# Epsilon and offset of a layer norm computed by ScalarE instead of VectorE, in a retention block with a mixture of experts

**Profile.** The page is one execution under the profiler, slowest core; times in us unless marked ns, Lnnn a source line. Parts: engine busy times, 40 slices in busy tenths (PEclk is TensorE's granted clock), DMA queues, the critical chain, the costliest instruction groups (busy, mean ns, idle before and its releaser), DMA issues.

```text
span 459.3 us, 8302 instructions
## 1 busy us (share of the span) xinstructions
PE 433.4 (94%) x2340; PEld 326.3 (71%) x2340; DVE 426.8 (93%) x1466; ACT 242.4 (53%) x449; POOL 221.4 (48%) x249
## 2 busy tenths in 40 slices
PE   7898999999999999999999999999999999998780
PEld 7777876777777777777777778777777777764440
DVE  6999899999999999999999999999999999999775
ACT  2234466555556655655655554665565565555431
POOL 3573212645545445544344534444344534667793
PEclk9899989999999999999999999999999999999887
DMA  8900000000000000000000000000000000001002
GB/s 234 255 1 1 3 0 0 2 0 2 2 1 2 0 1 1 1 3 0 0 2 1 1 1 1 2 0 2 1 1 1 1 2 0 1 24 47 24 23 69
DMA packets 13500, 8.23 MB, mean 18 GB/s; under 512 B 608, under 2 KB 13456, under 8 KB 13456
## 3 DMA queue, kind: packets, MB, share of 16 engines
q1 hardware_dynamic: 13376, 7.68, 5.8%
q10 hardware_dynamic: 80, 0.02, 0.0%
HBM read 5.60 MB, written 2.10 MB: 17 GB/s over the span
## 4 chain that ended last, share of the span: by engine, by line
PE 63%; DVE 22%; issue 6%; SPq 5%; POOL 3%; ACT 1%; DMA 1%; DVEq 0%; ACTq 0%; POOLq 0%
PE bank L268 7%; PE bank L272 7%; PE bank L269 7%; PE pair L330 5%; PE bank L347 4%; PE bank L437 4%; PE pair L353 4%; PE bank L403 4%; PE bank L441 4%; PE bank L337 4%; PE pair L355 3%; PE bank L379 2%; PE bank L276 2%; DVE prod L1057 2%; PE pair L276 2%
## 5 line engine op out<-in xcount | busy, mean ns | idle before, releaser
L1261 POOL TENSOR_TENSOR sum_four<-prod 128x512 f32<-128x512 f32 x32 | 41.0, 1280 | 64.8 <-DVE prod L1057 45.7
L1221 POOL TENSOR_TENSOR gn_r<-gn_v,minus_half 128x1 f32<-128x1 f32 x32 | 17.6, 548 | 112.0 <-DVE gn_v L999 112.0
L709 ACT ACTIVATE va<-bank,ln_off,ln_r 128x128 f32<-128x128 f32 x128 | 48.2, 459 | 31.2 <-DVE ln_off L1049 31.1
L1245 POOL TENSOR_TENSOR y_part<-y,y_part 128x512 fp32r<-128x512 f32 x32 | 40.6, 1270 | 35.1 <-ACT y_part L683 34.9
L353 PEld LDWEIGHTS pair<-va,scores 128*128 128x128 f32 x256 | 43.3, 191 | 17.1 <-issue 14.3
L353 PE MATMUL pair<-va,scores 128*128 128x129 f32 x256 | 49.2, 274 | 0.0
L659 ACT ACTIVATE a_in<-bank,params 128x512 f32<-128x512 f32 x32 | 22.0, 689 | 50.8 <-PE bank L272 50.8
L1057 DVE TENSOR_TENSOR prod<-bank,route 128x512 f32<-128x512 f32 x64 | 42.0, 682 | 0.7 <-PE bank L272 0.7
L683 ACT CAST y_part<-y 128x512 fp32r<-128x512 f32 x32 | 19.8, 618 | 42.0 <-PE bank L272 37.1
L355 PE MATMUL pair<-past,gt 128*128 128x129 f32 x192 | 37.1, 275 | 0.0
L268 PE MATMUL bank<-expert_w,xn 128*128 128x512 f32 x64 | 36.5, 570 | 0.0
(11 more groups left out here) (173 smaller groups left out, 1242.3 us busy)
## 6 DMA issues: line engine op xcount, KB each, us to landing
x_in<-in_L_attn_x_dram SPq DMA_DIRECT2D x8, 256.0 KB, 5.4
out_dram<-x_in SPq DMA_DIRECT2D x8, 256.0 KB, 2.4
wf<-in_L_attn_Wf_dram SPq DMA_DIRECT2D x2, 512.0 KB, 6.6
kqv<-in_L_attn_Wkqv_dram SPq DMA_DIRECT2D x1, 576.0 KB, 6.2
gelu<-in_L_ffn_We_dram SPq DMA_DIRECT2D x1, 512.0 KB, 8.3
wm<-in_L_attn_Wm_dram SPq DMA_DIRECT2D x1, 384.0 KB, 6.5
wm<-in_L_attn_Wm_dram SPq DMA_DIRECT2D x1, 256.0 KB, 4.7
zt<-in_L_ffn_be_dram SPq DMA_DIRECT2D x16, 4.0 KB
```

The lines of the kernel that those rows point to most:

```text
L709: last = act.activation(va[:, n % NB, c, 0:D], Z_BANK[:, c * P:(c + 1) * P], ACT.Identity, bias=ln_off[:, i, c:c + 1], scale=ln_r[:, i, c: ...
L1245: pool.tensor_tensor(y_part[:, 1, :], y[:, n % 2, :], y_part[:, 0, :].bitcast(F32), ALU.subtract).then_inc(y_rest, 1)
L1261: pool.tensor_tensor(sum_four[:, :, :], prod[:, 0:4, :], prod[:, 4:8, :], ALU.add).then_inc(four_set, 1)
```

**Old kernel.**

- time, median of 3 runs: 460.93 us (459.84 to 461.45)
- the profiled execution: 461.07 us, of which the span of its instructions is 459.3 us
- mean granted TensorE clock: 0.978
- TensorE busy: 433.4 us, 94%
- VectorE busy: 426.8 us, 93%
- ScalarE busy: 242.4 us, 53%
- GpSimd busy: 221.4 us, 48%
- chain that ended last: TensorE 63%, VectorE 22%, the rest issue, queues, GpSimd, ScalarE

**Reference program.**

```python
r = _retention(h, wk)                       # causal scores, row sums clipped, times v
a, gate = jnp.split(r @ w1 + b1, 2, axis=-1)
m = a * jax.nn.silu(gate) @ w2 + b2
y = _groupnorm1(m, gg, gb) + h              # one mean and variance a sequence
f = jax.nn.gelu(y @ wf1 + bf1_, approximate=False) @ wf2 + bf2_
h = _layernorm(f + y, lg, lb)               # (z - mean) / sqrt(var + 1e-5) * g + b, a token
```

**Change tried.** The epsilon is added by an activation on ScalarE (`norm_veps`), in the slot after `set_gelu_a`, with the constant in a new tile `epsilon` as bias. The offset is formed on ScalarE as well, at the head of `set_v`, which then waits for it. VectorE keeps `ln_mr`, and waits before it that the offset of the item two back has been read from the same buffer; its wait for `v_set` goes. GpSimd's steps are as before.

```diff
+        epsilon = sb("epsilon", P, 1)
...
+            def norm_veps(n):
+                act.wait_ge(ln_aggr, n + 1)
+                act.activation(ln_v[:, n % 2, :], ln_mv[:, n % 2, :, 1], ACT.Identity, bias=epsilon[:, :]).then_inc(ln_veps, 1)
+
             def set_v(n):
                 i = n % 2
+                act.wait_ge(ln_mr_set, n + 1)
+                act.activation(ln_off[:, i, :], ln_mr[:, i, :], ACT.Identity, scale=-1.0, bias=1.0).then_inc(ln_off_set, 1)
                 act.wait_ge(ln_off_set, n + 1)
...
                 step(set_gelu_a, n - 15)
+                step(norm_veps, n - 16)
...
                 last.then_inc(ln_aggr, 1)
-                dve.wait_ge(ln_aggr, n + 1)
-                dve.tensor_scalar(ln_v[:, n % 2, :], ln_mv[:, n % 2, :, 1], EPS, None, ALU.add).then_inc(ln_veps, 1)
 
             def norm_offsets(n):
                 i = n % 2
                 dve.wait_ge(ln_rstd, n + 1)
+                read(dve, n, ln_off_set, 2)
                 dve.tensor_tensor(ln_mr[:, i, :], ln_mv[:, i, :, 0], ln_r[:, i, :], ALU.mult).then_inc(ln_mr_set, 1)
-                dve.wait_ge(ln_mr_set, n + 1)
-                read(dve, n, v_set, 2)
-                dve.tensor_scalar(ln_off[:, i, :], ln_mr[:, i, :], -1.0, 1.0, ALU.mult, ALU.add).then_inc(ln_off_set, 1)
...
             dve.memset(minus_half[:, :], -0.5)
+            dve.memset(epsilon[:, :], EPS)
```

**Effect.** The edit saved 1.0% of the run time.

The changed kernel takes 456.07 us (median of 6 runs, 453.48 to 457.15), against 460.38 us for the kernel before (median of 6 runs, 459.32 to 462.83): ratio 0.990, 95% interval 0.9871 to 0.9929. The forecast was 456.3 us. The difference of about 1% is small but clear of the scatter. The profiled execution took 456.19 us with a span of 454.4.

What follows compares the result with a forecast made beforehand. TensorE sets the pace and VectorE adds 0.10 us an item; after 400 us TensorE waits for VectorE. Savings 2.4 + 2.1 + 0.2 = 4.7 from 461.07 give 456.4, stated as 456.3 us; range 453.2 to 459.3, forecast's own 455 to 458.

Steps and rivals of the forecast that it cites:

- What bounds the kernel: Middle: TensorE sets the 12.37 us period, VectorE's late group-norm handshake adds 0.10 an item; removing that gains 2.2 us.
- further 0.2 for item 3: Item 3, reached on a chain of VectorE where L1041 was not blocked: 0.2 us more, making the middle 2.4.
- Where VectorE's time went: Middle: removing both instructions saves VectorE some 1.44 us an item, most of it then spent waiting at L981 for L410.
- the fast item: Item in the old profile where L1041 took 0.17 us, L981 followed L410 by 0.32 and the period was 12.27.
- Why L1041 took 1.2 us: Epsilon addition on VectorE: stalled by GpSimd's L1245 through a shared port lock, over 1.2 us in 17 of 32 items.
- Whoever is second waits: VectorE and GpSimd at L1041 and L1245: the first to start holds the shared ports for its whole instruction.
- The last full items: From 398 to 428 us, where `gn_m` holds L410: VectorE's savings count in full, 2.1 us, bounds 0 and 4.0.
- The last three items: From 433 us, a chain through VectorE, GpSimd and ScalarE: 0.2 us for all three, as L1071 would be held.
- the epsilon's cover of 0.48 us: ScalarE, middle: epsilon would end at 244.54, GpSimd is busy in L1245 until 245.02, so the move costs nothing.
- the clock stays up: Rival 1, end of kernel: shorter TensorE idle time spares the halved clock after 428 us; 454 us, chance 0.12.
- Rival 3: L1046 and L1071, or a new wait for L403, inherit the stall; VectorE gives nothing back: 460.8 us, chance 0.10.
- Rival 4: Last items: item 30's epsilon queues behind item 31's `gelu` on ScalarE, 0.78 late; +1.4, 462.5 us, chance 0.08.

Runs made afterwards that it cites:

- the four instructions of one element: Kernel before, epsilon still on VectorE but as four additions of 128x1 instead of one of 128x4: 458.28 us, ratio 0.9934.
- the experiment with the pointer: Kernel before, epsilon still added by VectorE in the same place, but from a tile as pointer operand instead of a constant: 461.69 us, ratio 1.0005.
- the low group: Two of the changed kernel's six runs, nothing further changed: 453.48 and 453.75 us, mean clock 0.984, against 455.96 to 457.15 us for the others.

**Why the prediction was right.**

- *What bounds the kernel.* Right: TensorE at 12.37 us, with 0.10 us of it from VectorE's lateness at L981, and 12.27 without. All periods that don't add a bias or fold weights are 12.25 to 12.28 after the change, and the items 7 to 31 gave 2.35 us where the forecast had 2.2. Its further 0.2 for item 3 lies ahead of item 7, where the scatter of the start hides it. Of the sign of being wrong that was named, L414 still behind `gn_p` and L981 still at 0.49, the first half holds: L414 still starts 0.05 to 0.06 us after `gn_p`. The loop L410, `gn_p`, L414 is as closed as before, only its VectorE part is now as short as it can be.
- *Where VectorE's time went.* Right: the fast item told it. Of 1.44 us saved an item, 0.16 to 0.17 reached `gn_p`, and most of the rest became waiting (0.54 on average in 28 items at L989, 0.40 in 20 items at L970) or was lost at the two products of the experts (1.38 instead of 1.28 us).
- *Why L1041 took 1.2 us.* Right that it waits for GpSimd, shown by its ends, which follow GpSimd's in 29 items, and by the four instructions of one element, which don't wait. "Whoever is second waits" is too simple: with a pointer operand VectorE started 0.04 us ahead and waited all the same. That it is the form with a constant that waits was my own guess behind the experiment with the pointer, and wrong. (The items with about 0.88 us are five, not four.)
- *The last full items.* 2.15 us, forecast 2.1. Idle times before L410 (L411 in the timeline of the kernel after) against the forecast's "under 0.4, 0.3 and 1.8": none, 0.1 (too short for the row to print), and 1.70 in the row of 423.71 above.

```profile
404.52 0.27 PE L411 MATMUL bank<-gn_m,mean_r 128*128 128x2 f32 x1
...
414.05 0.27 PE L411 MATMUL bank<-gn_m,mean_r 128*128 128x2 f32 x1
```

- *The last three items.* Mis-sized: 0.2 us in the sum, 1.6 us in the trace. The step that failed is "L1071 ... would, I think, be held until GpSimd is through": in two of the three items it starts 0.02 us before GpSimd, so `z` and all behind it came earlier by what the offset had waited. With the offset alone moved, the stretch was 1.9 us shorter, with the epsilon alone 0.7 longer, so the gain is the offset's. Part of it may be the clock: before, it fell a second time at 442.5 us for 3.4 us in which TensorE worked, and in the changed kernel only at 444.1, when TensorE had nothing left to do. How much that gave no run separates.
- *ScalarE.* Epsilon 0.28 forecast, 0.29 measured in the middle; offset 0.28, measured 0.20. The Trainium skill's "ScalarE: Activation LUTs", section "What ACT_TABLE_LOAD costs", gave 0.28 and 0.19, and the trace agrees within 0.02 us with both. Both were hidden in the middle, and the epsilon's cover of 0.48 us was right to the tenth.
- *The sum* was right at 4.7 for 4.9 us in the profiled executions, with errors that offset each other: the last three items gave 1.4 us more than forecast, and 0.4 at the start and 0.8 at the last store, which the forecast didn't have, took 1.2 of it back. The middle and the last full items were right term by term; that the total fits so well is luck.
- *The rivals.* That the clock stays up is likely what 2 of the 6 runs have, the low group. Rival 3 (the stall is inherited) is true in spots: `ln_mr` in the last items, 0.69 us before and after; `ln_mr` at 425.20, which took 0.39 us where it had taken 0.15; and L1070 above. Rival 4 had its price in the wrong place: ScalarE late by 1.1 us costs 4 us in the tail, but the change itself makes it late by only 0.1 to 0.2.

**What to carry to other kernels.**

A tiny instruction with a long duration is a wait in disguise: compare its start and end with the instruction that runs on the neighbouring engine, and look for one item in which it was short, since that item shows what removing the wait will give. Then ask between which two points a saving counts. Here, as far as the start times tell, VectorE can't get ahead of TensorE at the experts' products, and is late only at L981. The offset stands in front of the first point, and taking it off bought nothing in the middle; the epsilon stands between the two, and moving it, or giving it a form that doesn't wait, bought all that was to be had there, 0.10 us an item of the 1.15. And look at the tail separately: here over half of the gain came from the last 70 of 460 us.

**What the runs showed of the hardware that I had not expected.**

- VectorE's `tensor_scalar` of 128x4 waits for a GpSimd instruction with a constant and with a pointer as operand (median 1232 and 1224 ns), the one of 128x1 doesn't (at most 154 ns).
- A lead over GpSimd as small as 0.02 us can spare VectorE (434.64 against 434.66), in the seam between two GpSimd instructions. It need not: with the pointer operand a lead of 0.04 us did not (342.74 against 342.77).
- The granted clock can fall to half behind 1.70 us of TensorE's idle time or not, in kernels that are otherwise alike there; 1.95 us of useless matmuls in that gap kept it up and gave 1.6 us back in the profile, in the changed kernel and in the one before.
- GpSimd takes 0.20 us for a product of 128x4, a fifth of the power of the same size (1.02 us).
